# Cross attention in one kernel: a new order of loads, stores and turned blocks, and a first batch of zero products

### What does this kernel compute?

```python
q = _split_heads(hidden_states @ w_q, HEADS)
k = _split_heads(text @ w_k, HEADS)
v = _split_heads(text @ w_v, HEADS)
out_text = _merge_heads(_sdpa(q, k, v))
mask_ip = _ip_mask(bbox, B, S, hidden_states.dtype)   # from boxes on a 64 x 32 grid
k_ip = _split_heads(ip_h @ w_k_ip, HEADS)
v_ip = _split_heads(ip_h @ w_v_ip, HEADS)
out_ip = _merge_heads(_sdpa(q, k_ip, v_ip, mask=mask_ip))
out = (out_text + out_ip) @ w_out + b_out
out = out + residual
```

### What does the change do?

SyncE's step now begins with the store of tile c - 7 (before, it ended with that of c - 6), then come the loads of x and of output weights, the residual of tile c - 5, and the turned blocks last. The late residuals come first in the epilogue. In the prologue the image K weights precede the text K weights, V's second pair comes ahead of K's fourth, and in step 0 K's fifth comes ahead of V's third. On ScalarE the turned blocks go out before the high parts of x, and the high part of o of unit 38 is made after the last blocks. VectorE turns the last unit ahead of a finish. Eleven matmuls of zeros run before the first q product. The o product of unit 0 is made later in its step, and the first image K product uses another bank and comes first.

```diff
@@ the constants, SyncE's prologue and step
+        WARM_BANK, WARM = 3, 11
+        K_PART_BANKS = [6, 7, 5, 5, 5]
...
                 sp.dma_start(ctx_sb[:, :, :], ctx).then_inc(ctx_loaded, 16)
+                load_k(0, wki_raw, w_k_ip, wki_loaded)
                 load_k(0, wk_raw, w_k, wk_loaded)
...
-                load_k(0, wki_raw, w_k_ip, wki_loaded)
...
                 load(("w_q", 4))
+                load_v(1, wv_raw, w_v, wv_loaded)
+                load_v(1, wvi_raw, w_v_ip, wvi_loaded)
                 load_k(3, wk_raw, w_k, wk_loaded)
                 load_k(3, wki_raw, w_k_ip, wki_loaded)
-                sp.dma_start(bias[:, :], b_out).then_inc(bias_loaded, 16)
 
             def step(c):
+                if exists(c - BEHIND_OUT - 1):
+                    store(c - BEHIND_OUT - 1)
                 for job in step_jobs(c):
                     load(job)
                 if c == 0:
-                    for g in range(1, 3):
-                        load_v(g, wv_raw, w_v, wv_loaded)
-                        load_v(g, wvi_raw, w_v_ip, wvi_loaded)
                     load_k(4, wk_raw, w_k, wk_loaded)
                     load_k(4, wki_raw, w_k_ip, wki_loaded)
+                    load_v(2, wv_raw, w_v, wv_loaded)
+                    load_v(2, wvi_raw, w_v_ip, wvi_loaded)
+                    sp.dma_start(bias[:, :], b_out).then_inc(bias_loaded, 16)
...
+                if exists(c - BEHIND_OUT + 1):
+                    residual(c - BEHIND_OUT + 1)
                 for kb in range(2):
                     move(c, kb)
-                if exists(c - BEHIND_OUT + 1):
-                    residual(c - BEHIND_OUT + 1)
-                if exists(c - BEHIND_OUT):
-                    store(c - BEHIND_OUT)
 
             def epilogue():
-                residual(UNITS - BEHIND_OUT + 1)
-                store(UNITS - BEHIND_OUT)
-                for c in range(UNITS - BEHIND_OUT + 2, UNITS):
+                for c in range(UNITS - LATE, UNITS):
                     residual(c)
-                for c in range(UNITS - BEHIND_OUT + 1, UNITS):
+                for c in range(UNITS - BEHIND_OUT - 1, UNITS):
                     store(c)
+                    if c + 2 < UNITS - LATE:
+                        residual(c + 2)
@@ ScalarE's step and epilogue
-                    if c > 1:
+                    if c > 2:
                         o_high(c - 2)
...
                     exp(c + AHEAD_S)
                     copy_q(c + AHEAD_Q)
+                    if c == 2:
+                        o_high(c - 2)
...
                     if exists(c + AHEAD_S):
                         exp(c + AHEAD_S)
-                    else:
-                        o_high(c - 1)
...
+                move_rest(c)
                 for job in step_jobs(c):
                     high(job)
-                move_rest(c)
...
+            def epilogue():
+                for c in range(UNITS - 2, UNITS):
+                    o_high(c)
@@ VectorE's prologue and step
+                nc.vector.memset(q[:, 0, 0:P], 0.0).then_inc(zeros_set, 1)
...
-                if exists(c - 2):
+                if c > 2:
                     o_low(c - 2)
-                if c == UNITS - 1:
-                    finish(c - BEHIND_OUT)
                 turn(c)
                 if exists(c + AHEAD_S):
                     sums(c + AHEAD_S)
-                if exists(c - BEHIND_OUT) and c < UNITS - 1:
+                if c == 2:
+                    o_low(c - 2)
+                if exists(c - BEHIND_OUT):
                     finish(c - BEHIND_OUT)
@@ TensorE's prologue and early step
+                pe.wait_ge(zeros_set, 1)
+                for n in range(WARM):
+                    nc.tensor.matmul(ps[:, WARM_BANK, 0:P], q[:, 0, 0:P], q[:, 0, 0:P], start=True, stop=True)
                 make_q(0, whole)
                 pe.wait_ge(ctx_loaded, 16)
+                k_image(0)
                 k_text(0)
-                k_image(0)
...
-                if exists(c - 2):
+                if c > 2:
                     make_o(c - 2)
...
+                if c == 2:
+                    make_o(c - 2)
```

More of the change, by code:

```diff
@@ L144, in xattn_kernel @@
         v_part_copied = sem("v_part_copied")
+        zeros_set = sem("zeros_set")
         mask_step = sem("mask_step")
@@ L402, in copy_k_part @@
                 act.wait_ge(k_part_made, g + 1)
-                nc.scalar.activation(img_part[:, 0, :], ps[:, K_BANKS[g], PART_COL:PART_COL + P], ACT.Copy).then_inc(k_part_copied, 1)
+                nc.scalar.activation(img_part[:, 0, :], ps[:, K_PART_BANKS[g], PART_COL:PART_COL + P], ACT.Copy).then_inc(k_part_copied, 1)
             def copy_v_part(g):
@@ L475, in step @@
                     high(("w_q", 4))
+                move_rest(c)
                 for job in step_jobs(c):
                     high(job)
-                move_rest(c)
-            turns(prologue, step, lambda: o_high(UNITS - 1))
+            def epilogue():
+                for c in range(UNITS - 2, UNITS):
+                    o_high(c)
+            turns(prologue, step, epilogue)
         @block.vector
@@ L718, in k_image @@
                 pe.wait_ge(wki_loaded[g % K_SLOTS], 16 * (g // K_SLOTS + 1))
-                image_part(K_BANKS[g], wki_raw[:, g % K_SLOTS, :, :], k_part_made)
+                image_part(K_PART_BANKS[g], wki_raw[:, g % K_SLOTS, :, :], k_part_made)
             def k_fold(g):
```

### What does the profiler show before the change?

The page is one execution under the profiler, slowest core; times in us unless marked ns, Lnnn a source line. Parts: engine busy times, 40 slices in busy tenths (PEclk is TensorE's granted clock), DMA queues, the critical chain, the costliest instruction groups (busy, mean ns, idle before and its releaser), DMA issues.

```text
span 421.6 us, 10750 instructions
## 1 busy us (share of the span) xinstructions
PE 398.4 (95%) x4430; PEld 290.2 (69%) x4430; DVE 337.4 (80%) x457; ACT 132.0 (31%) x196; POOL 155.4 (37%) x128
## 2 busy tenths in 40 slices
PE   4999799999999999999998999999999999999766
PEld 3787678667776767777766777777676777677445
DVE  4559478998998888999888988998898998896222
ACT  4236144534333322442233223432233322221000
POOL 0236522585525532452235522543346222322000
PEclk9999999999999999999999999999999999999969
DMA  8879937565667554765566545755566644555453
GB/s 293 337 268 365 227 83 215 163 189 143 177 170 231 134 139 129 193 172 154 131 192 173 132 128 154 209 151 142 133 188 177 145 133 124 140 127 128 110 195 129
DMA packets 42849, 72.96 MB, mean 173 GB/s; under 512 B 10544, under 2 KB 10672, under 8 KB 42800
## 3 DMA queue, kind: packets, MB, share of 16 engines
q1 hardware_dynamic: 37680, 67.02, 55.4%
q10 hardware_dynamic: 5120, 5.25, 5.5%
HBM read 35.53 MB, written 10.49 MB: 109 GB/s over the span
## 4 chain that ended last, share of the span: by engine, by line
PE 56%; DVE 13%; DMA 11%; SPq 9%; ACTq 4%; issue 3%; POOL 2%; ACT 2%; DVEq 0%
PE ps L626 43%; SPq L254 7%; DMA stage<-in_x 6%; PE ps L657 6%; PE ps L671 5%; ACTq L397 4%; DVE prob_t L527 3%; DMA stage<-in_w_out 2%; DVE text_max L491 2%; DVE prob L497 2%; DVE o_lo L533 2%; DMA res<-in_x 2%; PE ps L701 1%; DVE den L515 1%; SPq L236 1%
## 5 line engine op out<-in xcount | busy, mean ns | idle before, releaser
L351 POOL TENSOR_TENSOR prob<-prob,rden 128x1104 f32<-128x1104 f32 x40 | 82.2, 2055 | 212.2 <-DVE rden L520 212.2
L626 PE MATMUL ps<-x_hi,wq_hi 128*128 128x512 f32 x200 | 84.4, 422 | 6.0 <-DVE x_lo L588 6.0
L626 PE MATMUL ps<-o_hi,wo_hi 128*128 128x512 f32 x200 | 80.8, 404 | 2.5 <-DVE o_lo L533 2.5
L626 PE MATMUL ps<-x_lo,wq_hi 128*128 128x512 f32 x200 | 79.8, 399 | 0.0
L626 PE MATMUL ps<-o_lo,wo_hi 128*128 128x512 f32 x200 | 79.3, 396 | 0.0
L626 PE MATMUL ps<-o_hi,wo_lo 128*128 128x512 f32 x200 | 79.2, 396 | 0.0
L626 PE MATMUL ps<-x_hi,wq_lo 128*128 128x512 f32 x200 | 79.1, 396 | 0.0
L527 DVE STREAM_TRANSPOSE prob_t<-prob 128x1536 f32<-128x1536 f32 x40 | 70.7, 1766 | 0.0
L491 DVE TENSOR_REDUCE text_max<-ps 128x16 f32<-128x1104 f32 x40 | 52.1, 1303 | 22.1 <-PE ps L657 21.7
L432 ACT ACTIVATE o_hi<-ps 128x512 fp32r<-128x512 f32 x40 | 23.9, 599 | 142.5 <-PE ps L671 109.8
L389 ACT ACTIVATE prob<-prob 128x1232 f32<-128x1232 f32 x40 | 50.0, 1249 | 52.5 <-DVE prob L508 52.5
(11 more groups left out here) (55 smaller groups left out, 345.7 us busy)
## 6 DMA issues: line engine op xcount, KB each, us to landing
prob_k<-prob_t SPq DMA_DIRECT2D x320, 64.0 KB
stage<-in_x SPq DMA_DIRECT2D x38, 256.0 KB, 4.4
res<-in_x SPq DMA_DIRECT2D x37, 256.0 KB, 3.3
out_tiles<-res SPq DMA_DIRECT2D x37, 256.0 KB, 3.3
prob_k<-prob_t ACTq DMA_DIRECT2D x160, 32.0 KB
wk_raw<-in_w_k SPq DMA_DIRECT2D x5, 512.0 KB, 6.9
wki_raw<-in_w_k_ip SPq DMA_DIRECT2D x5, 512.0 KB, 6.1
wv_raw<-in_w_v SPq DMA_DIRECT2D x5, 512.0 KB, 7.0
```

Source lines behind the costliest of these rows:

```text
L351: nc.gpsimd.tensor_tensor(e[:, :, 0:TEXT], e[:, :, 0:TEXT], rden[:, par, 0, :].unsqueeze(2).to_broadcast([P, QT * HG, TEXT]), ALU.mult)
L626: return nc.tensor.matmul(ps[:, bank, :], w[:, g, P * kt:P * kt + P], m[:, b, kt, :], start=(n == 0), stop=(n == 3 * KD - 1))
```

### How fast was the old version?

| what | us |
|---|---|
| three timed runs | 423.92, 426.12, 426.66 |
| the profiled execution: its time, its span | 423.38, 421.6 |
| TensorE busy (matmuls) | 398.4 |
| VectorE, GpSimd, ScalarE busy | 337.4, 155.4, 132.0 |
| TensorE idle before its first product | 6.0 |
| the first 15 large products (one q tile) in the chain | 6.47 |
| 15 large products in the chain later | 3.76 |
| one unit's 8 blocks issued by SyncE | 4.95 |
| issue of one residual load, of one store | 0.58, 0.46 |
| store or residual, from issue to landing (median) | 3.3 |
| SyncE waiting for turned blocks, 38 times | 75.9 |

### Did it help?

Faster: a run takes 3.9% less time than it did.

The changed kernel takes 408.94 us, the median of four runs (408.24 to 410.28); the kernel before took 426.19 us (423.92 to 426.66). The ratio is 0.9609, 95% interval 0.9567 to 0.9651, so the change saves 17.2 us. The profiled execution took 409.03 us, with a span of 407.2 us; the two profiled spans lie 14.4 us apart.

What follows compares the result with a forecast made beforehand. TensorE, busy 398.4 of 421.6 us, was taken to set the pace in the middle, so only its idle time could be won back there. The sum was 426.1 - 5 - 2 - 2 - 1 = 416 us, range 410 to 423.

Steps and rivals of the forecast that it cites:

- the end: Last unit: turning ahead of the finish and residuals ahead of blocks start the turning near 388; 5 us saved.
- the boundaries between groups of rows: Where x tiles are fetched: ScalarE sending blocks before rounding x cuts waits for low parts of o; 2 of 2.5 us.
- K's fifth weights: Early stage: waits of 1.2 and 1.1 us should go, as these loads move ahead of a V pair; 2 us.
- the zeros: Kernel start: multiplied zeros may lift the clock sooner, though K's weights must land by then too; 1 us.
- The strongest way to slower: SyncE's queue: each residual waits 2.9 us for the preceding store, ahead of the blocks; 434 us; slower by over 1% 0.09.

### Why was the prediction wrong?

The forecast was faster, 416 us with a range of 410 to 423, and the kernel takes 408.9. It was a sum of four savings, taken from 426.1 us: 5 us at the end, 2 at the boundaries between groups of rows, 2 for K's fifth weights and 1 for the zeros. The direction was right. The steps that failed are sizes: the end gave 7.6 us and not 5, because the low clock behind TensorE's wait was left out of the sum and the product started a microsecond earlier than reckoned; the four savings were read from an execution 2.7 us shorter than the median they were taken from; the boundaries were credited to one order that alone moves nothing; and the zeros gave nothing.

**The main cause.** More than half of the saving seen in the profiles, 7.6 of 14.4 us, lies after the last unit's scores. There the kernel before chained three things in SyncE's and VectorE's lists. A finish that waited 4.24 us for a residual queued behind blocks stood ahead of the last turning; the last unit's blocks went out late for it; and the next residual, queued behind them, held the finish that stood ahead of the low part of o for which the last o product waited. The last link in the trace of the kernel before:

```profile
399.19 0.58 SPq L265 DMA_DIRECT2D res<-in_x  x1
...
402.54 0.75 DVE L545 SCALAR_TENSOR_TENSOR res<-ps,bias,res 128x512 f32<-128x512 f32 x1 [8.36 <-DMA res<-in_x]
...
403.20 0.68 DVE L533 TENSOR_TENSOR o_lo<-ps,o_hi 128x512 fp32r<-128x512 f32 x1
```

Counted from the start of the last scores, the last o product started at 27.63 us before and at 21.58 in the changed kernel. With only the finish put back ahead of the turning it started at 22.03, with only SyncE's order of blocks, residual and store back at 24.24, with SyncE's and ScalarE's orders back at 24.07, and with these two and the finish back at 27.62, as before. So the finish costs 0.4 us under the new queue orders and 3.5 under the old ones. With SyncE's new order the last blocks start 14.7 us after the last scores wherever the finish stands, since SyncE is behind a store's landing until then. With its old one they start as soon as they are turned, at 13.3 or 17.9 us, and the residual that the last step needs starts behind them. Neither part is "the" gain, and most of it needs both.

**The end was put at 5 us; it is 7.6.** The idea was right: the turning would start earlier and the blocks would wait for one store's landing. The product moved by 6.05 us, as TensorE's wait went from 6.30 to 0.26. The forecast had the blocks start 2.2 us earlier and they start 3.1 earlier, counted from the last scores. The part left out of the sum is the clock. Before, the granted clock was 0.50 in the 2 us after the wait and 0.75 in the next 4; from the last o product's start to the end of TensorE's last product it took 14.26 us, and now, at 1.00, 12.47, so 1.8 us less, 0.87 of them in the product itself (1.93 and 1.06 us). What follows TensorE's last product takes 3.3 us before and 3.5 now, so SyncE's new epilogue saved nothing that shows. The Trainium skill ("TensorE: Matmul & The Clock Gate", "HAM oscillation") counts the cost of throttled time as that time multiplied by one minus the ratio of the clocks; by that rule 0.50 over 2 us and 0.75 over 4, which is 4 us at half the clock, cost 2 us, an estimate, and the trace's 1.8 us is near it.

**The boundaries between groups of rows were put at 2 us; what the two profiles show there is 2.2, and 0.9 against the second profile of the kernel before.** These are the sums of the three intervals in which a group of x tiles is fetched, 30.0 and 28.7 us before and 27.9 in the changed kernel. The prediction gave this to ScalarE's order: blocks ahead of the rounding of x. With that order alone put back the three took 27.6 us and the middle stage 316.0 against 315.4, and no wait came back there. With SyncE's alone back, 28.1 and 316.0. With both back, in a profile of an execution longer than most, 36.0 and 326.3: a wait of 3.9 us at one boundary, and the clock at 0.81 and 0.84 behind it. The times say the same with less size: the medians are 410.9 and 412.4 us with one back, and the two shortest runs with both back took 416.4 and 418.9. So the step that failed is the one that gave the gain to one order. A reading that fits, but was not tried by itself: either x lands early enough (3.1 to 3.6 us from issue, where a residual's load no longer stands just ahead of it in SyncE's queue, against 4.4 before, 4.3 with SyncE's order alone back and 4.6 with both), or ScalarE does not make its blocks and the high part of o wait for it.

**The base.** The savings were read from an execution of 423.4 us and subtracted from a median of 426.1. The kernel before took 420.9 to 432.6 us over the runs of this study, at mean clocks of 0.976 to 0.992, and the changed one 408.2 to 410.3 at 0.998 to 1.00. The profiles account for 14.4 of the 17.2 us. The other 2.8 us fit further boundary waits and clock falls in usual executions, as the kernels with both orders back show them; of the kernel before itself this was not seen in a trace, and stays open.

**K's fifth weights were put at 2 us.** The waits of 1.2 and 1.1 us for them did go. With the V and K order put back, the stretch between the scores of units 2 and 3, where they fall, took 11.8 us instead of 10.6, so the mechanism is right and 1.2 us is the size shown. The kernel before took 12.9 and 12.5 us for it in its two profiles; which other part of the change brings the rest was not tried. The early stage as a whole gained 4.1 us in the first pair of profiles, but the kernel before took 56.5 us for it in its second profile and 58.4 in its first, so almost half of that is spread between executions.

**The zeros were put at 1 us; they are worth nothing.** They did raise the clock: the first product took 0.47 us instead of 0.77. But the first product cannot start before x is there (6.1 us with and 6.2 without), and the text K product starts at 12.84 us with its weights, with and without. With the zeros and the rest of the early stage taken out, the first scores started at 15.60 us, and with them at 15.59.

**The strongest way to slower did not come about.** It was that each residual waits 2.9 us for the store just before it, ahead of the blocks, so that SyncE's queue would set the pace. The waits are there, 49.8 us in 35, but 1.4 us each: a store lands a median of 2.3 us from issue where 3.3 was read before, and where x is fetched its loads are issued in that time. SyncE still has 23.5 us in which it waits for turned units, and putting its order back did not shorten the middle (316.0 against 315.4 us).

### What carries over to other kernels?

When a queue's list and a compute engine's list both hold back the same last step, price the pair: undoing one part delayed that step by 0.4 or 2.7 us, undoing both (with ScalarE's order, worth 0.6 alone) by 6.0. For an in-order queue, ask of each wait what stands behind it, not what it is for: moving a load ahead of transfers that wait for compute freed a finish, a low part and the last product at once. And price a wait of TensorE by the granted clock behind it as well as by its length, and take the base and the savings from the same execution.

### What did the runs show of the hardware?

Waits of nearly the same length left different clocks. Waits of 2.9 us ahead of the last o product and of 2.8 us at a boundary went with a granted clock of 1.00; one of 2.6 us at the first place in another kernel went with 0.72 over 10 us, one of 2.7 us at a boundary with 0.57 in the next 4, and one of 3.9 us with 0.81 and 0.84. The price differs too: the kernel before waited 6.30 and 6.25 us at the same place in its two profiles, and from there to the end of TensorE's last product it took 14.26 and 15.55 us, where six traces at 1.00 took 12.46 or 12.47. At half the clock products of 512 columns lay 0.43 us from start to start, and 0.23 at the full one; the Trainium skill ("TensorE: Matmul & The Clock Gate", "What's actually happening") names two states, 1.2 and 2.4 GHz, and the spacing of the first products (0.43, then 0.23 us) agrees.

The time of a kernel that stands near such waits is itself wide: the two kernels with both queue orders back ran from 416.4 to 425.3 and from 419.6 to 429.7 us, the changed kernel within 2.0 us. A single profile of such a kernel is one draw of them.
